# One expert number per tile in place of eight every eighth tile

**Profile.** One profiled execution on the slowest core, in us unless ns is written; L12 is line 12 of the kernel. 1 busy time (PEld: TensorE's weight loads), 2 busy tenths in 40 slices (PEclk: granted clock), 3 DMA queues, 4 the chain that ended last, 5 costly groups with the idle time before them and its releaser, 6 DMA issues. The chain is left out here.

```text
span 207.8 us, 4547 instructions
## 1 busy us (share of the span) xinstructions
PE 169.3 (81%) x1205; PEld 138.1 (66%) x1205; DVE 164.1 (79%) x638; ACT 129.1 (62%) x378; POOL 118.3 (57%) x136
## 2 busy tenths in 40 slices
PE   0899998999989999899999999999999899700000
PEld 0478863778555535398999999999999899600000
DVE  0779999657899698827989998999899899951890
ACT  3236630753789883078888888888888778612510
POOL 4243488370960031777777777777777777550640
PEclk9999999999996559999999999999999999965555
DMA  5995003970121000655556555666556761115931
GB/s 189 310 278 163 0 3 102 327 283 3 52 90 62 3 0 10 243 154 155 149 159 166 155 191 151 162 156 191 149 162 144 151 206 62 41 35 167 287 104 52
DMA packets 22893, 28.40 MB, mean 137 GB/s; under 512 B 2562, under 2 KB 14955, under 8 KB 22868
## 3 DMA queue, kind: packets, MB, share of 16 engines
q1 hardware_dynamic: 20372, 22.99, 37.8%
q0 software_dynamic: 2496, 5.12, 8.8%
HBM read 23.42 MB, written 4.67 MB: 135 GB/s over the span
## 5 line engine op out<-in xcount | busy, mean ns | idle before, releaser
L443 POOL DMA_INDIRECT HF<-hrows,token x39 | 38.3, 983 | 18.0 <-issue 10.7
L446 POOL DMA_INDIRECT results<-AD,into x39 | 39.2, 1006 | 14.8 <-issue 9.4
L1175 PEld LDWEIGHTS ps<-QK,w1s 128*128 128x128 f32 x312 | 40.8, 191 | 1.4
L1184 PE MATMUL ps<-w2x,QK 128*128 x312 | 41.3, 275 | 0.0
L1175 PE MATMUL ps<-QK,w1s 128*128 128x128 f32 x312 | 41.1, 274 | 0.0
L1184 PEld LDWEIGHTS ps<-w2x,QK 128*128 128x128 f32 x312 | 38.0, 191 | 0.0
L569 ACT ACTIVATE QK<-ps 128x512 f32<-128x512 f32 x39 | 23.3, 598 | 9.5 <-PE ps L1175 9.2
L583 ACT ACTIVATE QK<-QK 128x512 f32<-128x512 f32 x39 | 24.5, 628 | 0.1
L1026 PE MATMUL ps<-onesb 128*128 128x512 bf16 x86 | 22.6, 415 | 0.0
L899 DVE TENSOR_TENSOR QK<-QK 128x256 f32<-128x256 f32 x39 | 16.4, 421 | 3.3 <-ACT QK L583 3.2
L1026 PEld LDWEIGHTS ps<-onesb 128*128 128x128 bf16 x86 | 8.9, 107 | 11.8 <-issue 5.0
(11 more groups left out here) (185 smaller groups left out, 342.9 us busy)
## 6 DMA issues: line engine op xcount, KB each, us to landing
w1s<-W SPq DMA_DIRECT2D x39, 256.0 KB
QK<-results SPq DMA_DIRECT2D x8, 256.0 KB, 5.1
MB<-modrows SPq DMA_DIRECT2D x1, 1536.0 KB, 10.4
X<-x SPq DMA_DIRECT2D x4, 256.0 KB, 7.7
MB<-modrows SPq DMA_DIRECT2D x1, 1024.0 KB, 6.6
hrows<-H SPq DMA_DIRECT2D x4, 256.0 KB, 2.3
out<-xn SPq DMA_DIRECT2D x8, 128.0 KB, 1.9
cst<-const SPq DMA_DIRECT2D x1, 839.5 KB, 7.2
```

Source lines behind the costliest of these rows:

```text
L443: gp.indirect_dma_start(XG[:, t % UX, :], None, hrows, bass.IndirectOffsetOnAxis(token[:, t:t + 1], 0)).then_inc(s_xg[t % UX], 16)
L446: gp.indirect_dma_start(results, bass.IndirectOffsetOnAxis(into[:, t:t + 1], 0), yo[:, t % U, :], None).then_inc(s_res[t % U], 16)
L1175: ins = mm(ps[:, t % 2, c * P:(c + 1) * P], w1s[:, t % WS, c * P:(c + 1) * P], xT[:, t % 2, :], start=False, stop=c == FC - 1, skip_group_ ...
L1184: ins = mm(ps[:, YB[t % 3], 0:D1], RT[:, t % 2, c * P:(c + 1) * P], w2x[:, bass.ds(e * FC + c, 1), :].rearrange("p a d -> p (a d)"), start ...
```

**Timings so far.**

| | us |
|---|---|
| median of 3 timed runs (lowest, highest) | 208.28 (207.77, 208.81) |
| the profiled execution, its own time | 209.71 |
| its span | 207.8 |
| TensorE matmul busy | 169.3 (81%) |
| VectorE busy | 164.1 (79%) |
| ScalarE busy | 129.1 (62%) |
| GpSimd busy | 118.3 (57%) |

**Reference program.**

```python
def _L0_ffn_ref(x, Wr, br, W1, b1, g1, be1, W2, b2, g2, be2):
    E, K, D, F = 8, 2, 128, 512
    xt = x.reshape(-1, D)                      # 2048 tokens
    p = jax.nn.softmax(xt @ Wr + br, axis=-1)
    probs, idx = jax.lax.top_k(p, K)
    probs = probs / probs.sum(axis=-1, keepdims=True)
    h = jnp.einsum('td,edf->etf', xt, W1) + b1[:, None, :]
    h = _layernorm(jax.nn.relu(h), g1, be1)
    y = jnp.einsum('etf,efd->etd', h, W2) + b2[:, None, :]
    y = _layernorm(jax.nn.relu(y), g2, be2)
    gate = (jax.nn.one_hot(idx, E, dtype=x.dtype) * probs[..., None]).sum(axis=1)
    return jnp.einsum('te,etd->td', gate, y).reshape(B, S, D)
```

**Modification.** The constant EL goes from 8 to 1. Every t is then a multiple of EL, so each of SyncE, VectorE and TensorE takes one entry of `etab` at the top of each of its 39 iterations, where it took eight at the tops of five of them. The number of entries taken is the same.

```diff
 AHEAD = 14
 WS = 4
 YB = (4, 5, 2)
-EL = 8
+EL = 1
 D1 = D + 1
```

**After the run.** Faster: a run takes 1.2% less time than it did.

| | before | after |
|---|---|---|
| median, first comparison (us) | 208.03 | 205.69 |
| ratio after to before, 95% interval | | 0.9881 (0.9847 to 0.9916) |
| median, second comparison, another launch series (us) | 208.90 | 206.79 |
| ratio, 95% interval | | 0.9949 (0.9906 to 0.9992) |
| the profiled execution's own time and span | 209.71, 207.8 | 205.88, 204.1 |

By these ratios the change makes the kernel faster by 0.5 to 1.2%. The ratios are taken over fast executions alone, and as 7 of the 23 of the kernel before count as slow in the second comparison and none of the changed kernel, its medians over all of them differ by more (1.0%) than its ratio says. The single executions scatter by more than the gain (206.65 to 210.63 us for the kernel before in the second comparison). The loop in the trace repeats better: 88.10 and 88.02 us in the two profiles of the changed kernel.

The account below looks back on a forecast made before the run. TensorE was taken to set the loop's pace. From 208.3 us, 1.9 us of stops came off, giving 206.4; a small part of the loads staying visible made it 206.6 us, range 205.4 to 211.5.

Parts of the forecast that it names:

- TensorE sets the pace and its four stops cost 1.9 us: Tile loop: transposes 2.28 us apart without idle time; four stops for eight expert numbers cost 1.9 us.
- One load costs about 0.1 us: Ahead of each transpose: eight numbers cost 0.5 us beyond what is hidden, so one about 0.1 us.
- The strongest way to the other side: Fixed latency per load shows 0.13 us in each of 39 tiles, adding 5.1 us: 211.5 us; slower by over 0.5%: 0.25.
- TensorE's queue has room: Before each transpose: VectorE's sum ends 0.4 us before the instruction ahead of the load starts, so the load can hide.
- A load of 0.1 us on VectorE may just vanish: VectorE between L929 and L884: the operation fills 0.34 of 0.46 us, so a 0.1 us load may fit.
- The change takes these four stops away: TensorE in the loop: four stops, 1.9 us, vanish; one load ahead of each transpose replaces them.
- The first eight numbers cost nothing: Start of the loop: TensorE takes the first eight while waiting for gathered rows, so they cost nothing.
- SyncE is four tiles ahead: SyncE in the tile loop: it works four tiles ahead; no cost was put on its loads.

**Why the prediction was right in its outcome, and where its steps failed.**

Forecast were 206.6 us (205.4 to 211.5), faster by 0.8%; measured were 205.69 us, 1.2% faster, and 0.5% faster in a second comparison. The outcome was right, not all of its steps were, and it is in part luck that this did not show: VectorE's stops, which it left out, went away with the same edit as TensorE's, and the load of one number, which it made three times too cheap, was hidden all the same.

**The cause of the gain.** In the loop over the 39 tiles TensorE and VectorE hand each tile to and fro and run at nearly the same pace, 2.29 us. In the kernel before each takes its expert numbers eight at a time, at nearly the same point of the loop; such a load takes 0.60 us (the last one, of seven numbers, 1.05 to 1.07 us), more than the engine's queued work covers. In the changed kernel each takes one number per tile in 0.30 us, and this is hidden in nearly all tiles behind instructions already waiting in the engine's queue. Both have to change: with TensorE alone taking one number per tile the loop took 89.25 us, with VectorE and SyncE alone 89.35, with TensorE and VectorE 88.09, with all three 88.10 and 88.02, and before 89.42. These are single profiles, apart from the last; the times of whole executions scatter too much to tell the partly changed kernels apart. From the loop's first transpose to its first sum another 0.3 us was gained in the profiles where both were changed (4.31 us before; 4.02, 3.96 and 3.96 in the three profiles with both, 4.29 and 4.59 with one); that the loads are the cause there is not shown, as the second transpose also waits for gathered rows. That makes 1.6 to 1.8 us, 0.8%. The rest of the distance between the two profiled executions (3.8 us) lies ahead of the loop, where both kernels run the same code: the reduction that writes the expert table began at 80.06 us in the one and at 78.32 in the other, and between 78.0 and 80.0 in the rest, whatever was changed. That the first comparison's 1.2% exceeds the loop's share for the same reason is likely, but not shown.

**"TensorE sets the pace and its four stops cost 1.9 us": half right.** The stops were 1.92 us by the trace, and they are gone. That removing them pays on its own was wrong: with TensorE alone changed its long intervals vanished and the loop shrank by 0.17 us. VectorE has a ring of its own with ScalarE (L916, L573, L884 and back) that takes 2.28 us as well, and its own loads of eight lengthen L929 to L884 from 0.46 us to between 0.57 and 0.61 us, that of seven to 1.07 us; L884 then starts 0.05 us after the load's end. Before, TensorE's stop hid them: L884 started 0.03 us after ScalarE's L573 at every tile. The prediction read the idle rows, in which only the engine that comes last shows a stop, and took the other engine's load for free.

**"One load costs about 0.1 us": wrong, by three times.** It took the 0.5 us that eight numbers cost beyond what is hidden and went down to 0.1 us for one. By its own row a load of one number takes 0.30 us and a load of eight 0.60 us. From the end of the sum for which TensorE waits to the next transpose are 0.30 us without a load, 0.52 us with a load of one number in the changed kernel's first tiles, 0.82 us with a load of eight, and 3.05 to 3.13 us when TensorE takes the eight by eight loads of one in a row. The strongest way to the other side was that most of a stop is a fixed latency of each load, which then shows in every tile. Its first half is near the truth, as one number takes half the time of eight; its consequence, a kernel slower by some us, did not come, since the cost is hidden. It is not a fixed cost whatever the load takes, either: with a load of eight in every tile, most of them beginning at an entry that is no multiple of four, each of these took 1.93 to 2.18 us and the kernel 240.33 us.

**"TensorE's queue has room": right, and it carried the outcome.** A load of one is invisible where VectorE's sum ends early enough. The load begins 0.05 us after the sum's end and takes 0.30 us, and the transpose starts 0.17 us after it at the earliest. These 0.52 us have to fit into the lead of the sum over the first matmul of L1190 (0.35 to 0.52 us in ordinary tiles) plus the ordinary 0.14 us from there to the transpose. They do, or miss it by 0.03 us. Where the lead fell to 0.16 us, at tile 35, the load showed and the interval was 2.50 us instead of 2.29. The Trainium skill describes this run-ahead for VectorE and ScalarE (Perfetto Trace Analysis, "DVE / Act Engine Instruction"): an instruction is pushed into a wait queue, and the sequencer is then free to fetch the next while the semaphores are still open. The trace of VectorE agrees: the load for tile 8 runs from 103.43 to 103.73 us, beneath an operation that runs from 103.50 to 103.84, and between the starts of the operations around it are 0.46 us as without it. TensorE's load for that tile is over at 103.68, before the matmul that stands ahead of it in the program starts at 103.70.

**"A load of 0.1 us on VectorE may just vanish": right in its outcome**, 0.46 us both ways; the load of 0.30 us does not have to fit into the 0.12 us of idle time behind L929, as it runs beneath L929 itself.

**"The change takes these four stops away": 1.9 us taken off, 1.3 us seen in the loop.** Some 0.6 us came back in other tiles, of which the forecast had allowed 0.2 us for loads that stay visible. The largest part goes back to a loss of 0.25 us ahead of L916 on VectorE, marked "issue", behind which a load shows on TensorE (tile 35). It stands at the same instruction in all six profiles in which VectorE takes one number per tile and in neither of the two in which it takes eight; those two have 0.29 us of the same kind ahead of an L921 in the loop's third tile instead. So the change moves such a loss from one place of VectorE's program to another. What these losses are stays open.

**"The first eight numbers cost nothing": not decided.** TensorE's first load shrank from 0.78 to 0.49 us, and the first two transposes moved from 1.08 to 0.80 us apart. But with TensorE alone changed the load was as short and they stayed 1.06 us apart, for there the gathered rows came late.

**"SyncE is four tiles ahead", so its loads are free: right.** With them left at eight numbers the loop took 88.09 us.

**What to carry to other kernels.**

Where a dynamic index comes from memory, look up how long each load takes, under its own line, and where it stands: here one of 0.30 us behind queued work cost nothing, while one of 0.60 us, or eight in a row, stopped the engine. If two engines pace a loop together, take the cost from both, and look for the load of the second engine in its own row and in the distance between the operations around it, not in the idle rows. When the gain is smaller than the scatter of whole executions, compare the length of the changed stage, in several profiles if there are some.

**What the runs showed of the hardware that was not expected.**

- Taking one number from SBUF into a register takes 0.30 us on TensorE and VectorE and 0.27 us on SyncE; taking eight by one load 0.60, 0.60 and 0.53 us; taking seven 1.07, 1.05 and 0.94 us. Seven cost more than eight on all three engines. Eight loads of one number in a row take 2.9 us on TensorE, one beginning every 0.36 us.
- A load of eight numbers that starts at entry 4, 8, ... 28 of the table takes 0.59 to 0.66 us; one that starts at any other entry from 1 to 31 takes 1.93 to 2.18 us. All of this would fit a load that takes about 0.07 us once, 0.27 us for four numbers together that start at a multiple of four, and 0.23 us for each number by itself, where a load that starts askew takes all of its numbers singly: 0.07 + 0.23 for one, 0.07 + 2 x 0.27 for eight, 0.07 + 8 x 0.23 for eight that start askew, and 0.07 + 0.27 + 3 x 0.23 = 1.03 us for seven, where 1.05 to 1.07 were measured. This is an estimate fitted to the first three; no run varied the table's place or the count by itself. The Trainium skill gives some 0.2 us per register for the runtime's own register loads (Runtime: NRT & Kernel Launch, "Instruction fetch mechanics"), which read HBM. The table here lies in SBUF: by the estimate the single numbers cost about that, and the aligned eight, 0.60 us in all, much less.
- A row's releaser can be the wrong one: L884's 0.73 us of idle time carries ScalarE's name, though ScalarE had ended 0.64 us before and VectorE's load 0.05 us before. The timeline and the waits leave register loads out, while the view of their line has them with start and length.
